# First attention: weighing a key tile's values in two parts of 256 queries instead of one of 512

**Profile.** How to read it: one execution, slowest core, us unless ns; L and a number is a source line. 1 busy time by engine, 2 the same in 40 slices (tenths; PEclk the granted TensorE clock), 3 DMA queues, 4 the chain that set the end, 5 groups by cost and what they waited for, 6 DMA issues and landing times.

```text
span 1937.6 us, 31562 instructions
## 1 busy us (share of the span) xinstructions
PE 1798.6 (93%) x11864; PEld 1023.8 (53%) x11864; DVE 1367.7 (71%) x2098; ACT 1093.1 (56%) x2066; POOL 301.4 (16%) x246
## 2 busy tenths in 40 slices
PE   6998999999999999997788999999999988999998
PEld 5873333333333333333455555555555545888886
DVE  6878888888988888870675778888878822343343
ACT  3321777777777777776333166666666663233332
POOL 5443000000000000000111256000000003344433
PEclk9995999999999999999899689999999998999999
DMA  6594344444333333301479775675746401121110
GB/s 239 203 287 81 44 58 59 59 64 73 51 53 51 50 50 50 51 22 27 170 248 292 171 124 87 86 102 71 100 66 85 66 12 44 44 85 45 43 44 22
DMA packets 176571, 173.43 MB, mean 90 GB/s; under 512 B 80076, under 2 KB 132828, under 8 KB 174396
## 3 DMA queue, kind: packets, MB, share of 16 engines
q1 hardware_dynamic: 172860, 164.09, 42.7%
q0 software_dynamic: 1648, 5.13, 1.1%
q10 hardware_dynamic: 1936, 2.50, 0.4%
HBM read 98.85 MB, written 71.30 MB: 88 GB/s over the span
## 4 chain that ended last, share of the span: by engine, by line
PE 54%; issue 22%; DVE 7%; ACT 6%; DMA 4%; POOL 4%; SPq 1%; POOLq 0%; DVEq 0%; ACTq 0%
PE a_o_ps L926 13%; PE a_s L901 11%; ACT a_p L762 6%; PE a_ring L877 5%; PE g_down_ps L1795 5%; PE g_up_ps L1756 5%; PE g_gate_ps L1756 5%; PE r_pair_ps L534 4%; DVE rmax L799 3%; PE f_row_ps L1367 2%; PE r_v_ps L521 1%; DMA g_whole<-in_w_gate 1%; DMA k_scr<-f_parts 1%; PE g_t_ps L1765 1%; PE g_gate_ps L1782 1%
## 5 line engine op out<-in xcount | busy, mean ns | idle before, releaser
L762 ACT ACTIVATE a_p<-a_s 128x512 f32<-128x512 f32 (+1 forms) x1632 | 845.9, 596 | 338.1 <-PE a_s L901 307.3
L799 DVE TENSOR_REDUCE rmax<-a_ring 128x1 f32<-128x1024 f32 (+3 forms) x944 | 872.7, 965 | 140.5 <-PE a_ring L877 123.5
L926 PE MATMUL a_o_ps<-a_p,v 128*32 128x512 f32 (+3 forms) x3584 | 432.4, 561 | 1.1 <-ACT a_p L762 1.0
L877 PE MATMUL a_ring<-k,q 62*128 62x512 f32 (+3 forms) x896 | 352.6, 470 | 16.1 <-DVE rmax L799 15.7
L901 PE MATMUL a_s<-q,k 64*128 64x512 f32 (+3 forms) x1132 | 343.6, 398 | 20.9 <-ACT a_p L762 8.8
L877 PE MATMUL a_ring<-a_k,a_q 62*128 62x512 f32 (+3 forms) x896 | 328.5, 438 | 8.8 <-DVE rmax L799 8.5
L901 PE MATMUL a_s<-a_q,a_k 64*128 64x512 f32 (+3 forms) x1044 | 306.6, 387 | 18.3 <-ACT a_p L762 12.2
L901 PEld LDWEIGHTS a_s<-q,k 64*128 64x128 f32 x1132 | 176.3, 189 | 216.0 <-ACT a_p L762 192.2
L901 PEld LDWEIGHTS a_s<-a_q,a_k 64*128 64x128 f32 x1044 | 158.5, 185 | 184.1 <-ACT a_p L762 169.0
L877 PEld LDWEIGHTS a_ring<-k,q 62*128 62x128 f32 x896 | 161.3, 203 | 57.0 <-DVE rmax L799 39.4
L877 PEld LDWEIGHTS a_ring<-a_k,a_q 62*128 62x128 f32 x896 | 147.3, 184 | 29.6 <-DVE rmax L799 12.3
(11 more groups left out here) (180 smaller groups left out, 2320.5 us busy)
## 6 DMA issues: line engine op xcount, KB each, us to landing
v<-v_scr SPq DMA_DIRECT2D x64, 256.0 KB, 12.6
q<-q_scr SPq DMA_DIRECT2D x108, 128.0 KB, 7.2
k<-k_scr SPq DMA_DIRECT2D x54, 256.0 KB, 9.1
a_q<-q_scr SPq DMA_DIRECT2D x96, 128.0 KB, 7.3
a_k<-k_scr SPq DMA_DIRECT2D x48, 256.0 KB, 9.3
v_scr<-r_v SPq DMA_DIRECT2D x8, 1024.0 KB, 4.6
q_scr<-r_parts SPq DMA_DIRECT2D x16, 512.0 KB, 3.7
k_scr<-r_parts SPq DMA_DIRECT2D x16, 512.0 KB, 2.7
```

Of the source, the lines that this page charges most:

```text
L762: nc.scalar.activation(probs[j % 2][:, h:h + heads, lo:hi], s_ps[n % SB][:, 0:heads * (hi - lo)].rearrange("p (n w) -> p n w", n=heads), A ...
L799: nc.vector.tensor_reduce(out, scores, AX.X, ALU.max).then_inc(ring_free, 1)
L877: last = nc.tensor.matmul(ps[:, bank, at:at + hi - lo], q[rows, qt // CT, h + i, qt % CT * P:(qt % CT + 1) * P], k[rows, h + i, lo:hi], st ...
L926: last = nc.tensor.matmul(o_ps[h * VW:(h + 1) * VW, lo:CH], va[g % VSETS][:, kt, h, :], probs[j % 2][:, h, lo:CH], start=kt == 0, stop=kt ...
```

**Old kernel.**

| What | Value |
|---|---|
| median of three runs | 1946.21 us (1940.39 to 1959.61) |
| the profiled execution | 1939.64 us, span 1937.6 us |
| TensorE busy | 1798.6 us (93%), mean granted clock 0.966 |
| VectorE busy | 1367.7 us (71%) |
| ScalarE busy | 1093.1 us (56%) |
| stretch 300 to 700 us (400.00 us): TensorE, VectorE, ScalarE | 379.28, 358.37, 305.81 us, granted clock 1.00 |
| chain of waits, largest shares | PE a_o_ps L926 13%, PE a_s L901 11%, ACT a_p L762 6%, PE a_ring L877 5% |

**Task.**

```
attn  = einsum('bhqd,bhkd->bhqk', q, k) * scaling
probs = softmax(attn, axis=-1)
out   = einsum('bhqk,bhkd->bhqd', probs, v)
```

**Patch.**

`weigh` takes a range of queries. In `whole_group` it is called twice for a key tile, with queries 0 to 255 and 256 to 511, behind the second and the fourth score product of the next tile (and their products for the maxima); only the second call signals that the tile is weighed. The first product for the maxima of a group is no longer skipped, so that the two that fill a slot of the ring now stand beside the first and second score product, or beside the third and fourth.

```diff
-            def weigh(g, c, kt):
-                j, lo = step_number[g, c, kt], first_q(kt, c)
+            def weigh(g, c, kt, queries=None):
+
+                j, (lo, hi) = step_number[g, c, kt], queries or (first_q(kt, c), CH)
                 pe.wait_ge(exp_done, step_end[g, c, kt])
...
                 for h in range(GH):
-                    last = nc.tensor.matmul(o_ps[h * VW:(h + 1) * VW, lo:CH], va[g % VSETS][:, kt, h, :], probs[j % 2][:, h, lo:CH],
-                                            start=kt == 0, stop=kt == key_tiles(c)[-1])
-                last.then_inc(pv_done, 1)
+                    last = nc.tensor.matmul(o_ps[h * VW:(h + 1) * VW, lo:hi], va[g % VSETS][:, kt, h, :], probs[j % 2][:, h, lo:hi],
+                                            start=kt == 0 and lo == 0, stop=kt == key_tiles(c)[-1] and hi == CH)
+                if hi == CH:
+                    last.then_inc(pv_done, 1)
...
                         for h in range(GH):
-                            if h == GH - 1:
+                            make_next(heads)
+                            make_maximum()
+                            if h % 2:
+                                part = h // 2 * (CH // 2)
                                 for step in before:
-                                    weigh(*step)
-                            make_next(heads)
-                            if c or kt or h:
-                                make_maximum()
+                                    weigh(*step, (part, part + CH // 2))
```

**After the run.** Change in run time: -1.2%.

| What | Before | After |
|---|---|---|
| median of six runs | 1955.57 us (1940.39 to 1959.61) | 1930.61 us (1921.23 to 1936.11) |
| ratio after to before | | 0.9879, 95% interval 0.9852 to 0.9906 |
| profiled execution, span | 1937.6 us | 1922.1 us |
| first attention, from its first score product to the first transposition behind it | 188.1 to 908.8, 720.7 us | 187.1 to 882.2, 695.1 us |
| the rest of the span behind it | 1028.8 us | 1039.9 us |

What follows compares the result with a forecast made beforehand. A loop of waits, not a full engine, was taken to bound the first attention; 0.11 to 0.16 us less per tile over 256 key tiles gives 28 to 41 us, so 1912 us, range 1888 to 1945 us.

Steps and rivals of the forecast that it cites:

- The loop, and the tile's time: First attention: waits from fourth head's exponential through third product and weighing set 2.61 us a tile; change leaves 2.45 to 2.50 us.
- TensorE's order: First attention: two rounds of product pairs and half weighings, TensorE's own work, make 2.34 to 2.50 us a tile.
- VectorE's reductions: First attention: two reductions a tile need 2.36 us and two handovers, about 2.45 us.
- the half weighing: First attention, each of two rounds a tile: 0.50 us, up to 0.58 us where the weighing's tail is paid twice.
- The strongest way to the other side: Each switch to the weighing costs 0.43 not 0.33 us: 2.70 us a tile, about 1969 us; slower by over 1%: 0.12.
- the turns at the ends of the halves stay about as they are: First attention, ends of halves: the turns' cost was expected to stay about unchanged, beside 28 to 41 us gained over 256 tiles.

**Why the prediction was right on the direction and short on the turns.**

**The main cause.** The kernel became 1.2% faster because a key tile of the first attention takes 2.47 us instead of 2.61. Before, TensorE waited in each tile for the exponential of the fourth head, then ran the third product and the whole weighing before the fourth product could follow, and that loop took 2.61 us. With half of the weighing behind the second product and half behind the fourth, that wait is gone and TensorE's own work remains. The wait can be read between a tile's second and third product in the timeline of the kernel before, here at 610.73 and 611.35 us, the first product having started at 610.50 us:

```profile
610.73 0.39 PE L901 MATMUL a_s<-q,k 64*128 64x512 f32 x1
...
611.35 0.50 PE L901 MATMUL a_s<-q,k 64*128 64x512 f32 x1
```

0.62 us passed there, where products back to back, as the first and the second, follow after 0.23 us, so some 0.39 us of each tile was waiting. Not all of it was gained: two half weighings take 2 x 0.57 us where the whole one took 0.99 us, 0.15 us more, and the products of a tile take 0.10 us more than before without the wait (four steps of 0.33 us against 1.23 us), which leaves 0.14 us. That both the halving and the shifted ring are needed was shown by taking each away: with the weighing whole behind the fourth product a tile took 2.67 us and the kernel was 1.65% slower than before; with the two parts but the ring as before, 2.84 us and 4.8% slower; with the shifted ring alone, 3.27 us. A whole weighing behind the second product was not run, so it is not shown that no whole weighing would do.

**The loop, and the tile's time: right.** The prediction said that a loop and not a full engine bounded the tile, and that 2.45 to 2.50 us would remain, TensorE's order needing 2.34 to 2.50 us and VectorE's reductions about 2.45 us. It was 2.47 us, from two rounds of 0.33, 0.33 and 0.57 us; the half weighing, put at 0.50 to 0.58 us, came out near the upper figure. With every reduction cut to half its columns (1.23 to 0.69 us) the tile stayed at 2.47 us, so VectorE was not what set it, although the chain of waits puts 67% of the stretch on it.

**The strongest way to the other side: did not come.** The prediction named as the strongest way to a slower kernel that the step from a product to the weighing might cost 0.43 us each time. In the changed kernel two products follow each other before each weighing, and the step cost 0.33 us. The price of 0.43 us is real behind a lone product, one that starts after a wait or a weighing and has no second one behind it: it came back in all three kernels that had only a part of the change (the weighing whole behind the fourth product, the two parts with the ring as before, the shifted ring alone).

**The step that failed: "the turns at the ends of the halves stay about as they are".** The turns are the rounds at the end of each half of 512 queries in which TensorE also transposes the maxima and the weighed values. What they add to the half's eight tiles grew from 1.54 to 2.07 us. Over the 30 halves with maxima beside them, 8 x 0.14 us less 0.53 us is 0.59 us a half, some 18 us (whole halves, from a weighing to the same one of the next half, fell from 22.4 to 21.8 us, 0.67 us, some 20 us). The last group, which has no maxima beside it, went from 2.61 to 2.24 us a tile, 16 x 0.37 = 5.9 us more. Together 24 to 26 us, against 25.6 measured in the first attention and 28 to 41 predicted. The prediction had not set the last group apart, so it was luck that this group made up for part of what the turns took.

Why the turns grew is read from the two traces and was then tested. Before, some 0.39 us of each tile was waiting, and the transposition of the maxima and its lone score product, 0.63 us in all, cost 0.43 us net. After the change no such time is left: the lone product takes 0.43 us and the transposition 0.42 us, since its successor's slot in the ring is still being reduced and only half a weighing stands ahead to cover the 1.23 us, 0.85 us together. Another 0.20 us came where the next half's first weighing waits for ScalarE's copy of the weighed values, and the transposition of those values cost 0.09 us less than before. With the transpositions moved ahead of the lone product the first attention fell by 4.8 us alone, since the slot held the next product back; with the two reductions at the turns cut to a quarter of their columns as well, the turns took 1.11 us a half and the first attention fell by 26.0 us.

**The level.** The prediction subtracted from a median of 1946 us; with three more runs the kernel before had 1955.6 us. So the forecast of 1912 us missed by 19 us, some 9 of them by the level and some 9 by the gain (34 us forecast, 25.0 measured).

**What to carry to other kernels.**

When a producer, a consumer and a long piece of work on the same engine form a loop through few buffers, moving the long piece may only put it into another loop, as it did here; halving it and spreading the halves shortened the tile, but what shares the engine's order (here the ring of maxima) must be re-paired along with it. When a wait is taken away, the occasional work that used to hide in it can cost more (here 0.85 us instead of 0.43): count it again, by what now stands ahead of it. And when a chain of waits runs through an engine whose operation takes as long as the other engine's round, shorten that operation before believing it.

**What the runs showed of the hardware.**

The first product behind a weighing is dear each time. Its weight load starts with it (610.72 us for both) and the second product follows after 0.33 us, while two later products of the kernel before follow each other after 0.23 us. The Trainium skill says in "TensorEngine Tiling (Array Packing)", section "Key Properties", that a change of the tiling mode drains the engine; the trace fits that, since products use 64 rows and the weighing 128 rows by 32 columns, and a tile now has four such changes instead of two. But it does not show that the change of mode is the cause. In the kernel with the whole weighing behind the fourth product, a product that started at 314.39 us, 0.55 us behind another of its own shape and with no weighing between, was also followed by the next after 0.33 us (314.72): a break alone had the same price there.

TensorE's busy share hid waiting here: from 300 to 700 us it read 379.28 of 400.00 us before and 395.27 after, though some 0.39 us of each tile of 2.61 was waiting. The Trainium skill, "Perfetto Trace Analysis", section "Identifying the Most-Contended Engine", says that this share is no good measure of how close a kernel is to its roofline, and names the share of the weight loads as one of two to use instead. Here that one moved even less, from 148.33 to 150.49 us, though a tile then had eight more weight loads for the weighing; the times between the same instruction in successive tiles told the two apart.

Two reductions of 1024 columns in a row took 2.36 us before and three took 3.72 us after. One takes 1.22 to 1.23 us, so the starts were 1.14 us apart before and about 1.25 us after: VectorE followed itself faster before the change than under it, which fits that the products paced it.
